# The loads of box attention moved ahead of the block that uses them

## The chip, the cores and the metric

The kernel runs on 1 core of a Trainium2 chip (trn2). The metric is the device time of one execution, in microseconds. TensorE is called PE in the profile, VectorE DVE, ScalarE ACT, GpSimd POOL, SyncE SP.

## The reference

Two layers of a pre-norm decoder on x of shape (4, 256, 128), each sublayer added to x after a layer norm of its input. In order: a linear scan, block-sparse cross attention, a mixture of 8 experts (top 2), rotary self attention with 16 heads of 8, box attention, and a chain of three 128 x 128 products with tanh. The change touches the last but one, which in the reference is this (16 heads of 64, keys and values from a context of 256 rows for each of 4 batches):

```
emb = box_relational_embedding(boxes)
g = relu(einsum('bnmd,hd->bhnm', emb, Wg) + bg)
q = (queries @ Wq.T + bq); k = (keys @ Wk.T + bk); v = (values @ Wv.T + bv)
a = einsum('bhqd,bhkd->bhqk', q, k) / sqrt(64)
mn = softmax(log(clip(g, 1e-06)) + a)
out = einsum('bhqk,bhkd->bqhd', mn, v) @ Wo.T + bo
```

The embedding holds, for each pair of boxes, sines and cosines of four logarithms: of two distances and two ratios of sizes.

## The kernel before

The sublayers are phases, one after the other, each in a block of its own with a program for each engine (`scan_phase`, `cross_phase`, `moe_phase`, `rotary_phase`, `box_phase`, `chain_phase`, called in this order by `decoder`). At the end of a block all engines meet at a barrier (in the profile, waits on PEq L1410 stand for the end of the rotary block, L1575 for that of the box block). SBUF buffers are allocated at the head of a phase and given back at its end, so the phases share the space. Ahead of the barrier the first half of the next norm is done (`norm_ahead`).

The pair features of box attention are computed in `moe_phase` beside the experts and stored to DRAM (`box_store_sync`, L479: 4 stores of 1 MB, semaphore `pairs_stored`; the waves and sums of the sizes, 3 stores, `waves_stored`).

`rotary_phase` works 16 units (4 batches, 4 groups of heads) by a plan. GpSimd clears buffers at its head (`narrow_prepare`), SyncE has no program there at all. `n.oT`, the output of the P·V products, has room for two kinds of keys; the rotary attention uses one.

`box_phase` is ordered by `box_plan`, one list that TensorE, ScalarE and VectorE all walk through, each doing its part of an item. Items: K, Q, V projections (L1680, L1684), S scores in the layout for maxima (L1692), M transposed maxima (L1697), X scores again, transposed, minus the maxima (L1703, L1708), G the pair terms g (L1724), D denominators, R their spread, P the product with V, O the output projection. For batch 0 the order is K, K, Q, Q, V, V, eight S, M, four X, then X and G in turn. Ahead of the first K TensorE waits for `wk_loaded` (semaphore at 16). The first Q is preceded by four transposes of the normed x (`norm_tensor`, L202), a few idle products that keep TensorE busy (`keep_warm`, L213), and the wait for zT, which VectorE copies from PSUM (`norm_zT_vector`, L189). VectorE's own program runs `norm_z_vector(0)`, the whole norm of the second half (`norm_vector_half`, L125 to L150) and only then the plan, where that copy stands at the first Q. ScalarE scales two tiles (L157), copies K out of PSUM (L1791), then scales two tiles of the second half. PSUM slots are two: the first Q needs the bank of the first K back.

SyncE's program in `box_phase`: four loads of the wide weights in the order wk2, wq2, wv2, wo2 (L1603), the spreading matrix (L1604), two loads of the weight rows (L1606), the wait for the stores of MoE, own sums of batch 0 (L1617, two loads), then for the units u = 0 to 7 (batch, half of the keys) ten loads each into one of two buffers (L1628 eight, L1631 two). From u = 2 on each unit waits until the G products of unit u - 2 have read the buffer (`g_ready`), and behind each odd unit the own sums of the next batch wait for all G of the present one.

Of the kernel before, what the change touches and what calls it, by code (L numbers as in the profile page):

```python
# [24 lines left out]
P = 128  # L25
# [741 lines left out]
def narrow_buffers(nc, k, ctx, sublayer, kinds):  # L767
# [4 lines left out]
    n.oT = sb("oT", [P, 2, NG, KB, S])  # L772
# [633 lines left out]
def rotary_phase(nc, k):  # L1406
# [3 lines left out]
    with ExitStack() as ctx:  # L1410
        n = narrow_buffers(nc, k, ctx, "rotary", 1)
        n.gaps = False
        block = ctx.enter_context(nc.Block())

# [128 lines left out]
def box_phase(nc, k, ins):  # L1543
    s = norm_sems(k, "box")
    prep = k.sem("box_prep")
    wk_loaded, wv_loaded, wq_loaded, wo_loaded = (k.sem(f"box_{n}_loaded") for n in ("wk", "wv", "wq", "wo"))
    sums_loaded = k.sem("box_weights_loaded")
    pairs_loaded = [k.sem(f"box_pairs_loaded_{i}") for i in range(2)]
    sums_ready = k.sem("box_sums_ready")
# [4 lines left out]
    spread_loaded = k.sem("box_spread_loaded")  # L1554
# [20 lines left out]
    with ExitStack() as ctx:  # L1575
        def sb(name, shape, dt=F32):
            return ctx.enter_context(nc.sbuf_tensor(name, shape, dt))
        wide = sb("wide", [P, WIDE_COLS])
# [4 lines left out]
        spread = sb("box_spread", [P, H, DK])  # L1583
# [5 lines left out]
        pairs = sb("box_pairs", [P, 2, NQ, P])  # L1589
        sums = sb("box_sums", [P, NQ, H * QG])  # L1590
# [9 lines left out]
        @block.sync  # L1600
        def _(sp):
            for name, ready in (("wk2", wk_loaded), ("wq2", wq_loaded), ("wv2", wv_loaded), ("wo2", wo_loaded)):
                sp.dma_start(wide[:, WIDE_AT[name]], ins["wide"][:, WIDE_AT[name]]).then_inc(ready, 16)  # L1603
            sp.dma_start(spread[:, :, :].rearrange("p h c -> p (h c)"), ins["spread"]).then_inc(spread_loaded, 16)  # L1604
            for r in range(2):
                sp.dma_start(sums[DK * r:DK * r + RPAIR, :, :], ins["wg_rows"].unsqueeze(1).broadcast_to([RPAIR, NQ, H * QG]))\  # L1606
                  .then_inc(sums_loaded, 16)
            sp.wait_ge(k.waves_stored, 16 * (FORMS + 1))
            sp.wait_ge(k.pairs_stored, 16 * B)

            def own_sums(b):
                if b >= 1:
                    sp.wait_ge(g_ready, b * KB * NG4)
                own = k.size_sums.rearrange("x (b r) g w -> x b r g w", b=B)
                for r in range(2):
                    at = DK * r + RPAIR
                    sp.dma_start(sums[at:at + ROW10, :, :], own[:, b, r]).then_inc(sums_ready, 16)  # L1617

            for u in range(B * KB):
                b, kb = u // KB, u % KB  # L1620
                if u == 0:
                    own_sums(0)
                if u >= 2:
                    sp.wait_ge(g_ready, (u - 1) * NG4)
                for r in range(2):
                    for f in range(NPAIR):
                        at = DK * r + QG * f
                        sp.dma_start(pairs[at:at + QG, u % 2, :, :], k.pairs[b, P * r:P * r + P, f, kb * P:kb * P + P]  # L1628
                                     .rearrange("(n q) m -> q n m", q=QG)).then_inc(pairs_loaded[u % 2], 16)
                    at = DK * r + RPAIR  # L1630
                    sp.dma_start(pairs[at:at + ROW10, u % 2, :, :], k.size_waves[:, b * S + kb * P:b * S + kb * P + P]  # L1631
                                 .unsqueeze(1).broadcast_to([ROW10, NQ, P])).then_inc(pairs_loaded[u % 2], 16)
                if kb == 1 and b + 1 < B:
                    own_sums(b + 1)
# [348 lines left out]
def decoder(nc, ins, out):  # L1983
    with ExitStack() as ctx:
# [38 lines left out]
        with ExitStack() as crossing:  # L2023
            n = narrow_buffers(nc, k, crossing, "cross", 2)
            s = narrow_sems(k, "cross", 2)
            scan_phase(nc, k, ins, n, s)
            cross_phase(nc, k, n, s)
        moe_phase(nc, k, ins)
        rotary_phase(nc, k)
        box_phase(nc, k, ins)  # L2030
        chain_phase(nc, k, out)

# [53 lines left out]
```

## Time and profile before

| what | us |
|---|---|
| three runs | 664.34, 664.67, 668.21 |
| their median | 664.67 |
| the profiled execution | 663.85 |
| its span, first to last instruction | 662.1 |

In the profiled execution the blocks begin at about 160.5 (MoE), 287.4 (rotary attention), 396.5 (box attention) and 646.6 us (chain). "PEclk" is the clock granted to TensorE, 1.00 for 2.4 GHz and 0.50 for 1.2 GHz. In the page's slices each digit is a fortieth of the span, 16.6 us.

### The profile page before, as it was taken

How to read it: one execution, taken by the hardware profiler on the slowest of the kernel's cores; microseconds unless marked ns; L12 is line 12 of the kernel's file. 1: busy time of each engine (PE TensorE's matmuls, PEld its weight loads, DVE VectorE, ACT ScalarE, POOL GpSimd, SP SyncE). 2: the span in 40 equal slices, each digit the busy share in tenths (PEclk: the TensorE clock that was granted, in tenths of full speed). 3: DMA queues.
4: the chain of work that ended last, by engine and by line, in shares of the span. 5: the costliest groups of instructions: out<-in, count | busy, mean ns of one | idle time of the engine just before them, and what ended most of it. 6: DMA issues, size and time to landing. Idle time of an engine off the chain costs nothing. (4 is left out here: it accounts for less than half of the span.)

```text
span 662.1 us, 11810 instructions
## 1 busy us (share of the span) xinstructions
PE 559.1 (84%) x4791; PEld 376.8 (57%) x4796; DVE 388.9 (59%) x863; ACT 276.3 (42%) x390; POOL 16.6 (3%) x20
## 2 busy tenths in 40 slices
PE   5965768895999999973679977799999999999885
PEld 3752434443577766752434536386678568667563
DVE  4466778865363694177778744836635643663444
ACT  2442645672566799215457652051133015013112
POOL 5000000000000000040000000000000000000000
PEclk9988878997999999977869997989999999999798
DMA  5000000002900004300000008202500620340001
GB/s 200 1 0 0 2 1 1 2 1 62 325 1 1 1 0 170 128 2 0 1 1 2 1 2 230 54 1 31 65 2 1 67 29 2 40 55 1 2 1 32
DMA packets 24552, 25.17 MB, mean 38 GB/s; under 512 B 2548, under 2 KB 20884, under 8 KB 24212
## 3 DMA queue, kind: packets, MB, share of 16 engines
q1 hardware_dynamic: 24212, 23.43, 15.0%
q8 instruction: 39, 0.64, 0.4%
q10 hardware_dynamic: 288, 1.00, 0.4%
q14 instruction: 13, 0.11, 0.1%
HBM read 19.00 MB, written 5.41 MB: 37 GB/s over the span
## 5 line engine op out<-in xcount | busy, mean ns | idle before, releaser
L1390 PEld LDWEIGHTS ps<-w,hidden 128*128 128x128 f32 x512 | 65.9, 192 | 28.8 <-issue 24.4
L1390 PE MATMUL ps<-w,hidden 128*128 128x128 f32 x512 | 66.4, 275 | 1.4 <-ACT hidden L1352 1.4
L1848 DVE SCALAR_TENSOR_TENSOR box_e<-ps,box_e 128x512 f32<-128x512 f32 x64 | 41.0, 685 | 44.0 <-PE ps L1724 43.7
L1379 PE MATMUL ps<-zT,w 128*128 128x512 f32 x128 | 64.8, 595 | 1.3 <-DMA w<-in_w 1.3
L1795 ACT ACTIVATE box_e<-ps 128x1024 f32<-128x1024 f32 x32 | 32.7, 1023 | 65.8 <-PE ps L1708 65.3
L1782 ACT ACTIVATE box_factors<-ps 128x512 f32<-128x512 f32 x16 | 9.6, 597 | 98.2 <-PE ps L1743 98.2
L1352 ACT ACTIVATE hidden<-ps 128x512 f32<-128x512 f32 x64 | 36.4, 597 | 32.0 <-PE ps L1379 31.9
L974 ACT ACTIVATE cross_e<-ps 128x1024 f32<-128x1024 f32 x32 | 32.7, 1024 | 30.2 <-PE ps L904 30.0
L974 ACT ACTIVATE rotary_e<-ps 128x1024 f32<-128x1024 f32 x32 | 32.8, 1024 | 26.8 <-PE ps L904 26.2
L1833 DVE TENSOR_REDUCE box_top<-ps 128x4 f32<-128x1024 f32 x32 | 38.4, 1215 | 9.1 <-PE ps L1692 8.7
L1320 DVE SCALAR_TENSOR_TENSOR x<-ps,comb,x 128x128 f32<-128x128 f32 x64 | 17.8, 344 | 43.8 <-PE ps L1390 43.7
L1063 DVE TENSOR_REDUCE rotary_top<-ps 128x4 f32<-128x1024 f32 x32 | 37.9, 1220 | 5.7 <-PE ps L886 5.0
L1063 DVE TENSOR_REDUCE cross_top<-ps 128x8 f32<-128x1024 f32 x32 | 37.6, 1221 | 5.6 <-PE ps L886 5.2
L1692 PE MATMUL ps<-box_k,box_q 64*128 64x256 f32 x256 | 35.5, 400 | 1.9 <-DVE box_top L1833 1.6
L1703 PE MATMUL ps<-box_q,box_k 64*128 64x256 f32 x256 | 35.8, 399 | 0.7 <-DVE box_top3T L1837 0.5
L1724 PE MATMUL ps<-box_sums,box_pairs 42*128 42x128 f32 x512 | 35.3, 278 | 0.9 <-DVE box_e L1848 0.9
L1724 PEld LDWEIGHTS ps<-box_sums,box_pairs 42*128 42x128 f32 x512 | 31.1, 187 | 5.5 <-issue 5.4
L1692 PEld LDWEIGHTS ps<-box_k,box_q 64*128 64x128 f32 x256 | 22.3, 186 | 16.3 <-issue 7.0
L1756 PE MATMUL ps<-box_e,box_v 128*64 128x256 f32 x256 | 30.6, 383 | 0.0
L202 PE MATMUL ps<-const,z 128*128 128x128 f32 x48 | 12.5, 382 | 15.7 <-DVE z L150 14.3
L1703 PEld LDWEIGHTS ps<-box_q,box_k 64*128 64x128 f32 x256 | 23.4, 193 | 4.1 <-ACT box_e L1795 1.2
L1756 PEld LDWEIGHTS ps<-box_e,box_v 128*64 128x64 f32 x256 | 17.6, 137 | 10.9 <-issue 3.0
(259 smaller groups left out, 957.3 us busy)
## 6 DMA issues: line engine op xcount, KB each, us to landing
pair_features<-box_feat SPq DMA_DIRECT2D x4, 1024.0 KB, 5.7
box_pairs<-pair_features SPq DMA_DIRECT2D x64, 64.0 KB
w<-in_w SPq DMA_DIRECT2D x8, 256.0 KB, 5.9
box_rows<-in_box_rows SPq DMA_DIRECT2D x1, 2048.0 KB, 8.8
wide<-in_wide SPq DMA_DIRECT2D x4, 512.0 KB, 5.6
w<-in_w SPq DMA_DIRECT2D x1, 1536.0 KB, 9.2
box_pairs<-size_waves SPq DMA_DIRECT2D x16, 80.0 KB
weights<-in_weights ACTq DMA_DIRECT2D x1, 844.0 KB, 7.4
```

What stands on the lines that cost most here:

```text
L974: act.activation(n.e[:, r % 4, :, :].rearrange("p g c -> p (g c)"), k.ps[:, bank:bank + 2, :].rearrange("p a c -> p (a c)"), ACT.Exp, scal ...
L1063: ins = dve.tensor_reduce(out, k.ps[:, bank:bank + 2, :].rearrange("p r (h a c) -> p (r h) a c", h=2, a=kinds), AX_X, ALU.max)
L1352: act.activation(h[:, e % 2, c, half(part)], k.ps[:, 4 + i % 4, :], ACT.Gelu_apprx_tanh)\
L1379: pe.matmul(k.ps[:, 4 + i % 4, :], w1[:, e, tile(c)], k.zT[:, half(part)], start=True, stop=True).then_inc(hidden_ready, 1)
L1390: mm = pe.matmul(k.ps[:, 2 * (e % 2) + t // 4, tile(t % 4)], h[:, e % 2, c, tile(t)], w2[:, e, c, :], start=(c == 0), stop=(c == FC - 1))
L1692: mm = pe.matmul(k.ps[:, bank + h % 2, j // 2 * S:j // 2 * S + S], q2[r, h // 2, tile(item[2])], k2[r, h // 2, :], start=True, stop=True)
L1703: pe.matmul(k.ps[:, bank + h % 2, j // 2 * S:j // 2 * S + S], k2[r, h // 2, tile(item[2])], q2[r, h // 2, :], start=(j < 2), stop=False, s ...
L1724: mm = pe.matmul(out[:, :, j, :], pairs[at, u % 2, NG4 * item[3] + j, :], sums[at, NG4 * item[3] + j, :], start=True, stop=True)
L1756: mm = pe.matmul(k.ps[DK * side:DK * side + DK, 6 + n % 2, c % 2 * S:c % 2 * S + S], v2[:, b % 2, kb, h, :], e[:, (KB * b + kb) % 3, h, :] ...
L1795: ins_ = act.activation(e[:, (KB * b + item[2]) % 3, 4 * item[3]:4 * item[3] + 4, :].rearrange("p (c a) q -> p a c q", a=2), k.ps[:, bank: ...
L1833: ins_ = dve.tensor_reduce(top[:, t, 4 * item[3]:4 * item[3] + 4].rearrange("p (c a) -> p a c", a=2), k.ps[:, bank:bank + 2, :].rearrange( ...
L1848: ins_ = dve.scalar_tensor_tensor(out=part, in0=k.ps[:, G_BANK + 2 * (n % 2) + r, :] .rearrange("p (h q) -> p h q", h=H), scalar=1e-6, in1 ...
```

## The change

The wide weights, the weight rows with the own sums, the pair features of the first two units and the spreading matrix get buffers that are allocated ahead of the rotary attention and live to the end of box attention (`box_ahead`). SyncE gets a program in `rotary_phase`, `load_ahead`: all loads that stood ahead of unit 2 in `box_phase`, with their two waits, in the old order. What is left in `box_phase` begins at unit 2. The output buffer `n.oT` of the rotary attention is allocated for one kind of keys and not for two (for the cross attention, which has two, its size is as before). The semaphores are the same ones, made earlier.

```diff
--- before.py
+++ after.py
@@ -769,7 +769,7 @@
         return ctx.enter_context(nc.sbuf_tensor(f"{sublayer}_{name}", shape, dt))
     n = Parts()
     n.e = sb("e", [P, 4, G, S])
-    n.oT = sb("oT", [P, 2, NG, KB, S])
+    n.oT = sb("oT", [P, 2, NG, kinds, S])
     n.full = {"q": sb("q_full", [P, NT, D]), "k": sb("k_full", [P, NT, D])}
     n.parts = {"q": sb("q_parts", [P, NT, H, SEG], BF16), "k": sb("k_parts", [P, NT, H, SEG], BF16)}
     n.q = sb("q", [P, PAIRS, T], BF16)
@@ -1403,7 +1403,7 @@
 
 
 
-def rotary_phase(nc, k):
+def rotary_phase(nc, k, ins, ahead):
     s = narrow_sems(k, "rotary", 1)
     rope_step = k.sem("rotary_rope_step")
     W = k.w
@@ -1411,6 +1411,10 @@
         n = narrow_buffers(nc, k, ctx, "rotary", 1)
         n.gaps = False
         block = ctx.enter_context(nc.Block())
+
+        @block.sync
+        def _(sp):
+            load_ahead(sp, k, ahead, ins)
 
         @block.gpsimd
         def _(pool):
@@ -1540,18 +1544,65 @@
 SLOT_USERS = {"K": "act", "Q": "dve", "V": "dve", "S": "dve", "M": "dve", "X": "act", "O": "dve"}
 
 
-def box_phase(nc, k, ins):
+def box_ahead(nc, k, ctx):
+    def sb(name, shape):
+        return ctx.enter_context(nc.sbuf_tensor(name, shape, F32))
+    w = Parts()
+    w.wide = sb("wide", [P, WIDE_COLS])
+    w.pairs = sb("box_pairs", [P, 2, NQ, P])
+    w.sums = sb("box_sums", [P, NQ, H * QG])
+    w.spread = sb("box_spread", [P, H, DK])
+    w.wide_loaded = {n: k.sem(f"box_{n}_loaded") for n in WIDE_AT}
+    w.sums_loaded = k.sem("box_weights_loaded")
+    w.sums_ready = k.sem("box_sums_ready")
+    w.spread_loaded = k.sem("box_spread_loaded")
+    w.pairs_loaded = [k.sem(f"box_pairs_loaded_{i}") for i in range(2)]
+    return w
+
+
+def load_own_sums(sp, k, w, b):
+    own = k.size_sums.rearrange("x (b r) g w -> x b r g w", b=B)
+    for r in range(2):
+        at = DK * r + RPAIR
+        sp.dma_start(w.sums[at:at + ROW10, :, :], own[:, b, r]).then_inc(w.sums_ready, 16)
+
+
+def load_pairs(sp, k, w, u):
+    b, kb = u // KB, u % KB
+    for r in range(2):
+        for f in range(NPAIR):
+            at = DK * r + QG * f
+            sp.dma_start(w.pairs[at:at + QG, u % 2, :, :], k.pairs[b, P * r:P * r + P, f, kb * P:kb * P + P]
+                         .rearrange("(n q) m -> q n m", q=QG)).then_inc(w.pairs_loaded[u % 2], 16)
+        at = DK * r + RPAIR
+        sp.dma_start(w.pairs[at:at + ROW10, u % 2, :, :], k.size_waves[:, b * S + kb * P:b * S + kb * P + P]
+                     .unsqueeze(1).broadcast_to([ROW10, NQ, P])).then_inc(w.pairs_loaded[u % 2], 16)
+
+
+def load_ahead(sp, k, w, ins):
+    for name in ("wk2", "wq2", "wv2", "wo2"):
+        sp.dma_start(w.wide[:, WIDE_AT[name]], ins["wide"][:, WIDE_AT[name]]).then_inc(w.wide_loaded[name], 16)
+    sp.dma_start(w.spread[:, :, :].rearrange("p h c -> p (h c)"), ins["spread"]).then_inc(w.spread_loaded, 16)
+    for r in range(2):
+        sp.dma_start(w.sums[DK * r:DK * r + RPAIR, :, :], ins["wg_rows"].unsqueeze(1).broadcast_to([RPAIR, NQ, H * QG]))\
+          .then_inc(w.sums_loaded, 16)
+    sp.wait_ge(k.waves_stored, 16 * (FORMS + 1))
+    sp.wait_ge(k.pairs_stored, 16 * B)
+    load_own_sums(sp, k, w, 0)
+    for u in range(2):
+        load_pairs(sp, k, w, u)
+
+
+def box_phase(nc, k, ins, ahead):
     s = norm_sems(k, "box")
     prep = k.sem("box_prep")
-    wk_loaded, wv_loaded, wq_loaded, wo_loaded = (k.sem(f"box_{n}_loaded") for n in ("wk", "wv", "wq", "wo"))
-    sums_loaded = k.sem("box_weights_loaded")
-    pairs_loaded = [k.sem(f"box_pairs_loaded_{i}") for i in range(2)]
-    sums_ready = k.sem("box_sums_ready")
+    wk_loaded, wv_loaded, wq_loaded, wo_loaded = (ahead.wide_loaded[n] for n in ("wk2", "wv2", "wq2", "wo2"))
+    sums_loaded, pairs_loaded, sums_ready, spread_loaded = (ahead.sums_loaded, ahead.pairs_loaded, ahead.sums_ready,
+                                                            ahead.spread_loaded)
     slot_ready = k.sem("box_slot_ready")
     slot_freed = {"act": k.sem("box_slot_freed_act"), "dve": k.sem("box_slot_freed_dve")}
     g_ready = k.sem("box_g_ready")
     g_used = k.sem("box_g_used")
-    spread_loaded = k.sem("box_spread_loaded")
     den_ready = k.sem("box_den_ready")
     inverse_ready = k.sem("box_inverse_ready")
     spread_ready = k.sem("box_spread_ready")
@@ -1575,19 +1626,17 @@
     with ExitStack() as ctx:
         def sb(name, shape, dt=F32):
             return ctx.enter_context(nc.sbuf_tensor(name, shape, dt))
-        wide = sb("wide", [P, WIDE_COLS])
+        wide, pairs, sums = ahead.wide, ahead.pairs, ahead.sums
         q2 = sb("box_q", [P, NC, S])
         k2 = sb("box_k", [P, NC, S])
         v2 = sb("box_v", [P, 2, KB, H, DK])
         pick = sb("box_pick", [P, HQ, HS])
-        spread = sb("box_spread", [P, H, DK])
+        spread = ahead.spread
         top = sb("box_top", [P, NT, H])
         rest = sb("box_top_rest", [P, 2, H])
         top3 = sb("box_top3", [P, KB, P], BF16)
         top3T = sb("box_top3T", [P, S], BF16)
         e = sb("box_e", [P, 3, H, S])
-        pairs = sb("box_pairs", [P, 2, NQ, P])
-        sums = sb("box_sums", [P, NQ, H * QG])
         attT = sb("box_attT", [P, NC, S])
         inverse = sb("box_inverse", [P, S])
         factors = sb("box_factors", [P, 2, 2, S])
@@ -1599,39 +1648,13 @@
 
         @block.sync
         def _(sp):
-            for name, ready in (("wk2", wk_loaded), ("wq2", wq_loaded), ("wv2", wv_loaded), ("wo2", wo_loaded)):
-                sp.dma_start(wide[:, WIDE_AT[name]], ins["wide"][:, WIDE_AT[name]]).then_inc(ready, 16)
-            sp.dma_start(spread[:, :, :].rearrange("p h c -> p (h c)"), ins["spread"]).then_inc(spread_loaded, 16)
-            for r in range(2):
-                sp.dma_start(sums[DK * r:DK * r + RPAIR, :, :], ins["wg_rows"].unsqueeze(1).broadcast_to([RPAIR, NQ, H * QG]))\
-                  .then_inc(sums_loaded, 16)
-            sp.wait_ge(k.waves_stored, 16 * (FORMS + 1))
-            sp.wait_ge(k.pairs_stored, 16 * B)
-
-            def own_sums(b):
-                if b >= 1:
+            for u in range(2, B * KB):
+                b, kb = u // KB, u % KB
+                if kb == 0:
                     sp.wait_ge(g_ready, b * KB * NG4)
-                own = k.size_sums.rearrange("x (b r) g w -> x b r g w", b=B)
-                for r in range(2):
-                    at = DK * r + RPAIR
-                    sp.dma_start(sums[at:at + ROW10, :, :], own[:, b, r]).then_inc(sums_ready, 16)
-
-            for u in range(B * KB):
-                b, kb = u // KB, u % KB
-                if u == 0:
-                    own_sums(0)
-                if u >= 2:
-                    sp.wait_ge(g_ready, (u - 1) * NG4)
-                for r in range(2):
-                    for f in range(NPAIR):
-                        at = DK * r + QG * f
-                        sp.dma_start(pairs[at:at + QG, u % 2, :, :], k.pairs[b, P * r:P * r + P, f, kb * P:kb * P + P]
-                                     .rearrange("(n q) m -> q n m", q=QG)).then_inc(pairs_loaded[u % 2], 16)
-                    at = DK * r + RPAIR
-                    sp.dma_start(pairs[at:at + ROW10, u % 2, :, :], k.size_waves[:, b * S + kb * P:b * S + kb * P + P]
-                                 .unsqueeze(1).broadcast_to([ROW10, NQ, P])).then_inc(pairs_loaded[u % 2], 16)
-                if kb == 1 and b + 1 < B:
-                    own_sums(b + 1)
+                    load_own_sums(sp, k, ahead, b)
+                sp.wait_ge(g_ready, (u - 1) * NG4)
+                load_pairs(sp, k, ahead, u)
 
         @block.gpsimd
         def _(pool):
@@ -2026,8 +2049,10 @@
             scan_phase(nc, k, ins, n, s)
             cross_phase(nc, k, n, s)
         moe_phase(nc, k, ins)
-        rotary_phase(nc, k)
-        box_phase(nc, k, ins)
+        with ExitStack() as boxes:
+            ahead = box_ahead(nc, k, boxes)
+            rotary_phase(nc, k, ins, ahead)
+            box_phase(nc, k, ins, ahead)
         chain_phase(nc, k, out)
```

## Rows read from the trace of the kernel before

**Rows 1.** The page of the profile: busy time of each engine, TensorE's slices

```profile
PE 559.1 (84%) x4791; PEld 376.8 (57%) x4796; DVE 388.9 (59%) x863; ACT 276.3 (42%) x390; POOL 16.6 (3%) x20
PE   5965768895999999973679977799999999999885
```

**Rows 2.** Windows: us, busy PE, PEld, DVE, ACT, POOL (count), PEclk, DMA share, GB/s

```profile
396.50:430.00 33.50, 24.61 (x118) 16.38 (x119) 21.57 (x43) 5.37 (x13) 0.66 (x6) 0.85 0.58 140
430.00:640.00 210.00, 202.86 (x1940) 144.50 (x1942) 108.41 (x160) 51.69 (x72) 0.00 (x0) 0.98 0.19 23
430.25:433.66 3.41, 3.41 (x20) 2.96 (x20) 0.00 (x0) 1.02 (x1) 0.00 (x0) 0.50 0.00 0
```

**Rows 3.** A wait of TensorE in box attention; landing times of the wide loads (L1603)

```profile
PE ps L1680 <- DMA wide<-in_wide: 5.0, 1, 5.0
...
DMA to landing us min/median/max: 3.9/5.6/6.9
```

**Rows 4.** Timeline, 394 to 418 us: start us, us, engine, line, what, [idle before <- what ended it]

```profile
394.34 1.16 PE L1112 MATMUL ps<-weights,zT 128*128 128x128 f32 x8 [0.69 <-ACT zT L1117]
...
396.56 1.78 SPq L1603 DMA_DIRECT2D wide<-in_wide  x4
396.57 0.88 ACT L157 ACTIVATE z<-x,shift,rstd 128x128 f32<-128x128 f32 x2 [2.29 <-PEq L1410]
...
400.54 6.58 PE L1680 MATMUL ps<-ctxT,wide 128*128 128x256 f32 x16 [5.04 <-DMA wide<-in_wide]
...
400.80 0.60 DVE L150 TENSOR_SCALAR z<-x,mv,rstd 128x128 f32<-128x128 f32 x2
...
404.36 1.57 ACT L1791 ACTIVATE box_k<-ps,weights 128x256 f32<-128x256 f32 x4 [6.91 <-PE ps L1680]
...
406.95 0.60 PE L202 MATMUL ps<-const,z 128*128 128x128 f32 x4
...
407.59 0.69 DVE L189 COPY zT<-ps 128x512 f32<-128x512 f32 x1 [6.18 <-PE ps L202]
...
408.33 3.72 PE L1680 MATMUL ps<-zT,wide 128*128 128x256 f32 x16
...
417.20 0.48 SPq L1631 DMA_DIRECT2D box_pairs<-size_waves  x1
```

**Rows 5.** Timeline behind the barrier at the end of box attention, 646 us

```profile
646.70 0.46 PE L1966 MATMUL ps<-weights 128*128 128x128 f32 x2 [0.65 <-PEq L1575]
646.70 0.60 DVE L150 TENSOR_SCALAR z<-x,mv,rstd 128x128 f32<-128x128 f32 x2 [0.33 <-PEq L1575]
```

**Rows 6.** Windows of half a microsecond, columns as in rows 2: PEclk falls, comes back

```profile
396.00:396.50 0.50, 0.00 (x0) 0.00 (x0) 0.29 (x1) 0.00 (x0) 0.00 (x0) 0.61 0.00 0
...
406.00:406.50 0.50, 0.50 (x3) 0.40 (x2) 0.00 (x0) 0.00 (x0) 0.00 (x0) 0.65 1.21 211
```

**Rows 7.** Timeline of TensorE, the first X of box attention

```profile
430.00 1.88 PE L1703 MATMUL ps<-box_q,box_k 64*128 64x256 f32 x8 [0.54 <-DVE box_top3T L1837]
```

**Rows 8.** The start of the rotary attention: one row of the timeline, two windows

```profile
289.35 1.11 PE L202 MATMUL ps<-const,z 128*128 128x128 f32 x4 [4.67 <-DVE z L150]
...
287.00:290.00 3.00, 0.65 (x3) 0.65 (x4) 2.04 (x3) 0.88 (x2) 2.54 (x2) 0.50 0.02 5
...
293.00:294.00 1.00, 1.00 (x8) 1.00 (x7) 0.44 (x1) 0.00 (x0) 1.00 (x1) 0.64 0.00 0
```

**Rows 9.** SyncE's last stores of MoE, and a window after them, columns as in rows 2

```profile
252.54 12.47 SPq L479 DMA_DIRECT2D pair_features<-box_feat  x3
...
272.00:276.00 4.00, 4.00 (x24) 2.81 (x24) 0.00 (x0) 1.19 (x2) 0.00 (x0) 1.00 0.02 4
```

**Rows 10.** Engines beside DMA traffic: a window in MoE, and VectorE's copies of Q (L1825)

```profile
172.00:176.00 4.00, 4.00 (x14) 2.09 (x14) 0.00 (x0) 2.05 (x4) 0.00 (x0) 1.00 1.18 399
...
L1825 DVE TENSOR_TENSOR box_q<-ps,weights x8: 1224/1225/1225, 410.4 to 569.7; 128x1024 f32<-128x1024 f32 x8
```

**Rows 11.** DMA queues: the one that fetches instructions

```profile
q8 instruction: 39, 0.64, 0.4%
```

## Prediction

> **What bounds the kernel now.** I read the page first [rows 1]. TensorE is busy 559.1 of 662.1 us, more than any other engine, and the row of slices shows where it is not: among others in slices 24 to 26, 381 to 430 us, three 7s between stretches of 9s. Box attention begins in their midst. The windows then split box attention in two [rows 2]. From 430 to 640 us TensorE is busy 202.86 of 210 us: whatever reaches 430 earlier ends earlier by as much, since the loops behind it are TensorE's own. From 396.5 to 430 it is busy 24.61 of 33.5 us. So the stretch in which the change works is one that has room, and what is saved there is carried to the end by a saturated engine. The table of waits names one DMA that TensorE waited for in box attention [rows 3]: the first quarter of the wide weights (wk2), 5.0 us, once. The time to landing of these four loads is 3.9 us at least; wk2 is the first of them. The timeline shows the place [rows 4]: TensorE ends the rotary attention at 395.5 (394.34 + 1.16), SyncE issues wk2 at 396.56, and 3.98 us later, at 400.54, the first K projection starts.
>
> **The wait that goes.** In the new kernel wk2 is in place since some 292 us, and TensorE starts on K when the barrier between the two blocks opens. ScalarE's first instruction starts at 396.57 [rows 4], and after the next barrier TensorE's first matmul stands at the same instant as VectorE's first instruction, 646.70 [rows 5]. So K starts at 396.6 instead of 400.54: 3.9 us earlier.
>
> **What is late next, without regard to the clock.** Behind K come four transposes of z, VectorE's copy to zT, and the Q projections. From the rows: transposes 406.95 to copy 407.59 is 0.64 us, copy to Q at 408.33 is 0.74 us [rows 4]. The 16 Q matmuls take 3.72 us at full clock [rows 4], and K's 16 have the same shape. The transposes start 0.17 us before the modelled end of K (406.95 against 400.54 + 6.58 = 407.12), so K takes 3.55 us to the next instruction, 0.222 us for each matmul. K would be through at 400.15 and the copy could be at 400.80. But VectorE is then not free: in its program the whole norm of the second half stands ahead of the copy, and its last two instructions run from 400.80 to 401.40 [rows 4]. The copy is at 401.45, Q at 402.19. Q moves by 408.33 - 402.19 = 6.1 us. That is the most that this stretch can give; beyond it VectorE's norm is the bound. ScalarE doesn't enter: its two copies of K take 1.57 us each, against 1.78 us of matmuls for each, and the second one ends near 402, two microseconds before the second Q projection wants its bank.
>
> **The clock.** K does not run at full clock before: the granted clock falls to half within the half microsecond 396.0 to 396.5 and is whole again only in 406.0 to 406.5 [rows 6]. It fell some 0.6 us after the last matmul of the rotary attention, and that is before 396.6: TensorE's work up to there is untouched by the change, so in an execution like this one K starts at half clock, 1.2 GHz. How soon it comes back I take from three restarts: X at 430.00 with full clock at 433.66, 3.7 us [rows 2, 7]; the rotary attention's first transposes at 289.35 with full clock at 293.7 (0.64 in the window 293 to 294), 4.4 us [rows 8]; K itself, from 400.54 to 406.35 (0.65 in the window 406.0 to 406.5), 5.8 us [rows 6]. At half clock a K matmul takes 0.437 us: from 400.54 to the transposes at 406.95 are 6.41 us, the last 0.6 of them at full clock, in which 2.7 matmuls fit, so 13.3 had 5.81 us. A restart that needs r us at half ends K at 396.6 + 3.55 + r x (1 - 0.222 / 0.437) = 400.15 + 0.49 r. For r = 3.7 that is 401.96, the copy at 402.60, Q at 403.34: 5.0 us earlier. For r = 4.4 it is 4.6 us, for 5.8 it is 3.9 us, and for r = 0 it is the 6.1 us from above. I take r = 3.5 (K through at 401.87, Q at 403.25), so 5.1 us, a little under the quickest of the three: the new K starts one microsecond after the last matmul and not five, and is dense work from its first instruction.
> The Trainium skill (TensorE: Matmul & The Clock Gate, the section on HAM oscillation) puts low clock at a burst's start down to the DMA wait ahead of the burst; by it, with the wait gone, K runs at 2.4 GHz and the gain is 6.1 us. The trace of this kernel disagrees in so far as the clock was down before most of that wait had passed. It is a rival below.
>
> **What is added to the rotary attention.** All 29 transfers are moved, and none is new: 4 of wide, spread, 2 of weight rows, 2 of own sums, 16 of pairs, 4 of waves. SyncE issues them from 396.56 to 417.7 [rows 4], 21.1 us, so from 287.4 to about 308.5 in the new kernel. SyncE has no program of its own in that block, which lasts until 396.5, so 88 us are left. The two waits moved with them are met on arrival: the last stores of pair features are issued by 265.0 (252.54 + 12.47) and the traffic has died down to 4 GB/s in 272 to 276 [rows 9]. So no order to another engine is late, and the barrier isn't held up. The traffic itself, 4.7 MB (140 GB/s over 33.5 us [rows 2]), falls in a stretch with next to none (5 GB/s in 287 to 290 [rows 8]). Does it slow the engines' work? In 172 to 176 us the DMA engines are all busy at 399 GB/s and TensorE is busy 4.00 of 4.00 us; VectorE's copy of Q takes 1224 to 1225 ns in all eight cases, the first two in the middle of the traffic of 410 to 413 us, the rest mostly clear of it [rows 10]. So I put it at 0, above bounded by 0.7 us and below by 0 (nothing is taken out of the rotary attention, and where the traffic leaves box attention the same rows show that it cost no engine anything). What is left is instruction fetches, at 1.1 us each on average (0.4% of 16 x 662.1 us over 39 packets [rows 11]), of which one on the chain might come late by part of its own length.
> The smaller edits come to 0. The output buffer of the rotary attention is halved, but what ScalarE writes there is not. In the box block SyncE now starts with the wait for the eighth G, own sums of batch 1, then the loads of the third and fourth buffers: the same order and the same semaphores as before. Nothing else reads an address that matters.
>
> **The sum.** -3.9 (start of K), -1.1 to -1.2 (what K takes less, after the bound by VectorE and a late clock), 0 for the rotary attention: -5.1 us. The profiled execution took 663.85 us (span 662.1, 1.75 around it), so 658.75. The three runs have a median of 664.67; with the profiled one the middle of four is 664.51, 0.66 above it. Forecast: 659.4 us, a change of 0.8%. A measurement of this kernel can tell about 1% from no change, which is 6.6 us here: the likeliest verdict is "within 1%".
>
> **Rivals.**
> A. The clock never falls between the two blocks: 6.1 us, 658.4. For it: the pause is 1.1 us, not 5.0. Against it: the fall at 396.1 to 396.5.
> B. The later clock changes with the shift. Half clock in 430.25 to 433.66 covers the start of the X matmuls with TensorE busy all 3.41 us [rows 2]; it costs 3.41 / 2 = 1.7 us. The clock fell there a quarter of a microsecond behind the start of the first X at 430.00 [rows 7], after a stretch in which TensorE mostly waited for VectorE's maxima. That stretch stays, but whether and where the clock falls in it may change. Without it: 5.1 to 6.1 plus 1.7, 6.8 to 7.8 us, 657.7 to 656.7. The same price with the other sign, one more such stretch elsewhere: 3.4 us, 661.1.
> C. K runs at half clock nearly to its end, as before (r = 5.8): 3.9 us, 660.6. For it: the recovery there took 5.8 us; against it: the two other restarts took less.
> D. Slower. At the start of the rotary attention's block each engine branches to new instructions, and 16 KB of fetches stand in 287 to 290 (5 GB/s x 3 us) [rows 8]. If a fetch has to wait until the weights queued ahead of it are through (2.1 MB of wide, 0.5 of spread, 0.5 of rows at the 399 GB/s of rows 10, 7.9 us), that stall sits on a chain of VectorE and TensorE with little slack: -5.1 + 7.9 = +2.8, 667.3. It decides against the change from a stall of 5.1 us on; over 1% slower it takes 11.8. Against it: MoE's window in rows 10 lies under loads of the same kind, and TensorE isn't starved there; box attention's start has the same loads and the same branch, and VectorE starts at once and runs its norm through to 401.40 [rows 4].
> The Trainium skill (Runtime: NRT & Kernel Launch, instruction fetch mechanics) says that a taken branch out of what is prefetched forces a fetch by DMA before the engine goes on. That this happens at block starts fits the fetches seen there; that it stalls by more than about a microsecond no row shows.
> E. Nothing is gained, because something else that I overlook opens at 400 us: 664.5.
>
> **How the numbers follow.** Forecast with its neighbourhood (4.4 to 5.7 us) 0.42; A 0.20; B with the good sign 0.19, with the bad one 0.04; C 0.09; D 0.03; E 0.03. Over 1% faster needs 6.6 us: B with the good sign and a corner of A, 0.22. Slower by over 1% is only the far end of D and an upset elsewhere, 0.02. The rest, 0.76, is within 1%. Range: at the fast end B on top of A, 664.5 - 7.8 = 656.7; at the slow end C with one more half-clock stretch, 660.6 + 1.7 = 662.3.
>
> **What would show it.** After: no transfer issued between 396 and 420 us; the first K matmul at 396.6; the copy to zT at 401.4 to 402.6; Q at 402.2 to 403.3; X at about 425; the end at about 657. The last of the 29 issues by 309 us. The rotary attention from 287.4 to 395.5 as long as before. The forecast is wrong in its main term if K does not start by 397; in the second if Q is not earlier by more than K; in the third if the rotary attention lasts over 1 us longer; and in the carrying to the end if the gain at Q is not the gain of the span, in which case the granted clock behind 420 us is where to look.

## The result, and the profile after

The changed kernel takes 661.5 us (median of 20 runs, 660.3 to 665.33), the kernel before 666.68 (20 runs, 663.67 to 669.64): 5.2 us less by the medians. The ratio of the times is 0.9938, with a 95% interval of 0.9921 to 0.9954, so 0.5 to 0.8% faster. Of the four times that stood ahead of the prediction, three (663.85, 664.34 and 664.67) lie at the quick end of what the kernel before does, and one (668.21) at the slow end.

The page of the changed kernel, busy time and slices as in [rows 1]:

```profile
span 660.4 us, 11815 instructions
...
PE 562.5 (85%) x4796; PEld 377.8 (57%) x4796; DVE 388.8 (59%) x863; ACT 276.3 (42%) x390; POOL 16.6 (3%) x20
...
PE   5964778895999999975778988799999999999784
...
PEclk9988878997899999978759998989999999999897
DMA  5000000002900004336000000002200500220001
GB/s 200 1 0 0 2 1 1 1 2 62 327 1 1 1 0 170 128 126 160 1 1 1 2 2 0 1 1 45 51 1 1 94 1 2 52 43 1 2 1 32
```

The DMA engines now work in slices 18 and 19, at the head of the rotary attention, and are idle where box attention begins (slices 24 to 26). SyncE's timeline says the same: the first and the last of the 29 moved issues of the new kernel.

```profile
289.85 2.16 SPq L1584 DMA_DIRECT2D wide<-in_wide  x4
...
308.53 0.45 SPq L1578 DMA_DIRECT2D box_pairs<-size_waves  x1
```

The place of the change in the timeline of the changed kernel (times from the span's start; box attention begins at 399.10), to be read beside [rows 4]; the third line is K, the last but one Q, the last the first X:

```profile
396.88 1.16 PE L1112 MATMUL ps<-weights,zT 128*128 128x128 f32 x8 [0.69 <-ACT zT L1117]
...
399.12 0.88 ACT L157 ACTIVATE z<-x,shift,rstd 128x128 f32<-128x128 f32 x2 [2.29 <-PEq L1410]
...
399.14 5.27 PE L1703 MATMUL ps<-ctxT,wide 128*128 128x256 f32 x16 [1.10 <-PEq L1410]
...
402.72 1.57 ACT L1814 ACTIVATE box_k<-ps,weights 128x256 f32<-128x256 f32 x4 [2.72 <-PE ps L1703]
...
403.35 0.60 DVE L150 TENSOR_SCALAR z<-x,mv,rstd 128x128 f32<-128x128 f32 x2
...
404.24 0.60 PE L202 MATMUL ps<-const,z 128*128 128x128 f32 x4
...
404.88 0.69 DVE L189 COPY zT<-ps 128x512 f32<-128x512 f32 x1 [0.93 <-PE ps L202]
...
405.63 3.72 PE L1703 MATMUL ps<-zT,wide 128*128 128x256 f32 x16
...
427.39 2.08 PE L1726 MATMUL ps<-box_q,box_k 64*128 64x256 f32 x8 [0.54 <-DVE box_top3T L1860]
```

K starts with the first instructions of the other engines and waits for no DMA: the 1.10 us in its brackets are the pause at the barrier. Q starts 6.53 us after the block, against 408.33 - 396.55 = 11.78 before: 5.25 us earlier. X comes 28.29 us after the block's start (before 33.45): 5.16. And the next block begins with

```profile
643.95 0.46 PE L1989 MATMUL ps<-weights 128*128 128x128 f32 x2 [0.65 <-PEq L1626]
```

which is 244.85 us after the start of box attention, before 250.15 [rows 5]: 5.30 us. At the end of the block as much is gained as at Q, though the stretches of half clock behind Q have moved on the way (told with the failed steps below).

The clock around K, in windows of half a microsecond (us, busy PE, PEld, DVE, ACT, POOL, PEclk, DMA share, GB/s), to be read beside [rows 6]:

```profile
398.50:399.00 0.50, 0.00 (x0) 0.00 (x0) 0.34 (x1) 0.00 (x0) 0.00 (x0) 0.92 0.00 0
402.00:402.50 0.50, 0.50 (x3) 0.40 (x2) 0.43 (x3) 0.00 (x0) 0.00 (x0) 0.67 0.00 0
```

It was full until some 0.2 us before K's start and came back about 3.2 us after it (0.67 in the second window: full clock in its last third). So K ran its first 3.2 us at 1.2 GHz, not 5.8.

The two profiled executions differ by only 1.7 us all the same (span 660.4 against 662.1). The blocks show where the rest is. Ahead of MoE's first load: 160.46 us before, 160.20 after, -0.3. From MoE's first load to the rotary attention: 126.95 us before, 129.65 after, +2.7. The rotary attention: 109.14 and 109.25, +0.1. Box attention -5.3. From the chain's first matmul to the store of the result: 11.71 and 12.78, +1.1. The change edits neither MoE nor the chain. What differs there is the granted clock. These are windows of the kernel before: the first experts, the last part of box attention (used further down), and the whole chain,

```profile
164.00:170.00 6.00, 4.95 (x15) 2.22 (x16) 2.56 (x14) 3.04 (x6) 0.00 (x0) 1.00 0.96 305
621.39:628.22 6.83, 5.86 (x56) 2.76 (x60) 0.92 (x2) 0.00 (x0) 0.00 (x0) 0.50 0.01 2
646.70:658.41 11.71, 7.73 (x35) 4.68 (x36) 6.91 (x28) 3.90 (x9) 0.00 (x0) 0.85 0.00 0
```

and of the changed one, first experts and chain:

```profile
164.00:170.00 6.00, 5.21 (x6) 2.19 (x7) 2.35 (x13) 1.19 (x2) 0.00 (x0) 0.50 0.94 302
643.95:656.73 12.78, 7.67 (x36) 5.20 (x36) 6.90 (x28) 3.91 (x9) 0.00 (x0) 0.80 0.00 0
```

The profiles of the experiments below tell the two apart. MoE's 126.95 us is the exception: all eleven other profiles, three of them of kernels in which K still waits for wk2, have 128.7 to 129.7. So those 2.7 us are not the change's; the profile from which the forecast was made had a quick MoE. The chain's 1.1 us come with the change: without further edits to TensorE's work it takes 11.7 us in both profiles in which K waits for wk2 (the kernel before, all but wk2 ahead), and 12.78 in all four in which K does not (the changed kernel twice, only wk2 ahead, wide loaded three times). One of each, all but wk2 ahead and then the changed kernel again:

```profile
648.90:660.61 11.71, 7.98 (x36) 4.66 (x36) 6.91 (x28) 3.90 (x9) 0.00 (x0) 0.85 0.00 0
```

```profile
643.78:656.56 12.78, 7.67 (x36) 5.23 (x36) 6.90 (x28) 3.91 (x9) 0.00 (x0) 0.79 0.00 0
```

So by the blocks the change is worth 5.3 - 1.1 = 4.2 us. Why half clock covers more of the chain's work when box attention begins without the wait was not tried.

### The profile page after: what moved, and what is told of

It reads as the page before. It is cut to its first block and busy times, and to the rows that moved or that the text cites. A ratio compares the mean times of both kernels' runs of the same rounds, so it can differ in the third digit from the quotient of the medians.

```text
span 660.4 us, 11815 instructions
## 1 busy us (share of the span) xinstructions
PE 562.5 (85%) x4796; PEld 377.8 (57%) x4796; DVE 388.8 (59%) x863; ACT 276.3 (42%) x390; POOL 16.6 (3%) x20
## 5 line engine op out<-in xcount | busy, mean ns | idle before, releaser
L1379 PE MATMUL ps<-zT,w 128*128 128x512 f32 x128 | 67.5, 618 | 1.3 <-DMA w<-in_w 1.3
L1379 PEld LDWEIGHTS ps<-zT,w 128*128 128x128 f32 x128 | 20.9, 200 | 7.0 <-issue 6.7
```

The costliest lines, as they stand in the source:

```text
L1379: pe.matmul(k.ps[:, 4 + i % 4, :], w1[:, e, tile(c)], k.zT[:, half(part)], start=True, stop=True).then_inc(hidden_ready, 1)
```

## The experiments

Times counted "from the block" start at GpSimd's first instruction of box attention. Each kernel ran beside the kernel before on the same chip; three batches of them, in which the kernel before had medians of 666.51 (29 runs), 667.36 (25) and 666.74 (23). The changed kernel itself was in the first of them alone, so kernels of the other two are compared with it through the kernel before. An interval is 0.3 to 0.8% wide, 2 to 5 us, so two rows that lie 2 us apart are not told apart by their times. K, Q, X and the block are read from one profile each.

| kernel | K, Q, X from the block | block | median (runs) | ratio to before (95%) |
|---|---|---|---|---|
| before, profile | 3.99, 11.78, 33.45 | 250.15 | | |
| changed | 0.04, 6.53, 28.29 | 244.85 | 661.5 (20) | 0.9938 (0.9921 to 0.9954) |
| changed, again | 0.04, 6.35, 28.11 | 244.53 | 662.27 (12) | 0.9948 (0.9924 to 0.9971) |
| only wk2 ahead | 0.04, 6.64, 28.36 | 245.17 | 662.25 (12) | 0.9941 (0.9914 to 0.9968) |
| all but wk2 ahead | 3.77, 11.69, 33.37 | 250.14 | 666.65 (12) | 1.0018 (0.9996 to 1.0039) |
| idle products at the barrier | 0.04, 5.51, 27.18 | 240.91 | 659.91 (6) | 0.9894 (0.9856 to 0.9931) |
| z transposed inside K | 0.04, 5.69, 27.45 | 244.19 | 659.2 (9) | 0.9887 (0.9853 to 0.992) |
| wide loaded three times | 0.04, 6.49, 28.26 | 244.80 | 662.5 (10) | 0.993 (0.9904 to 0.9956) |
| idle products ahead of X | 0.04, 6.34, 28.01 | 240.48 | 659.65 (7) | 0.989 (0.9853 to 0.9928) |
| all three | 0.05, 4.01, 25.79 | 238.24 | 656.24 (6) | 0.9854 (0.982 to 0.9887) |
| before, idle products in the wait | 4.07, 9.01, 30.67 | 247.46 | 662.04 (12) | 0.9944 (0.9914 to 0.9974) |
| the same, and ahead of X | 3.96, 8.90, 30.58 | 244.70 | 662.98 (10) | 0.9946 (0.9918 to 0.9974) |

**The changed kernel again.**

> The changed kernel itself, as the measure for the others. Counted from the first instruction of box attention: K at 0.04 us, Q at 6.5 us if the clock comes back in 3.2 us, 5.6 us if it never fell; the block of box attention 5 us shorter than before (250.1 us). The run's time: 4 to 6 us less than the kernel before, moved by up to 2.5 us to either side by the clock in MoE and in the chain, which the change doesn't touch.

Q is at 6.35, the block 5.6 us shorter, the time 4.2 us less by the medians. This run, not the first one, is the measure for the kernels of its own batch.

**Which of the 29 loads matter.** First only wk2 was moved:

```diff
 def load_ahead(sp, k, w, ins):
-    for name in ("wk2", "wq2", "wv2", "wo2"):
-        sp.dma_start(w.wide[:, WIDE_AT[name]], ...)
+    sp.dma_start(w.wide[:, WIDE_AT["wk2"]], ...)
...
         @block.sync    # box_phase
         def _(sp):
+            load_rest(sp, k, ahead, ins)
             for u in range(2, B * KB):
```

> Only wk2 is loaded during the rotary attention; the other 28 transfers stand in box attention again. Theory (one wait is the whole gain): K at 0.04 us, Q at 6.5 us from the block's start, time 4 to 6 us below the kernel before, the same as the full change within 1 us. Rival (the other loads matter too, by their traffic beside K or by landing late): Q later than 7.5 us, gain 2 to 3 us below that of the full change.

Then all but wk2:

```diff
-    for name in ("wk2", "wq2", "wv2", "wo2"):
+    for name in ("wq2", "wv2", "wo2"):
...
         @block.sync    # box_phase
         def _(sp):
+            sp.dma_start(wide[:, WIDE_AT["wk2"]], ...).then_inc(wk_loaded, 16)
             for u in range(2, B * KB):
```

> All is loaded ahead except wk2, which SyncE issues at the start of box attention. Theory: K waits for it again, some 3 to 4 us (alone in the queues it may land a little sooner than the 3.98 us of before), Q at 10.5 to 11.8 us, time within 1.5 us of the kernel before. Rival (the traffic taken away gives a good part): 3 us or more below the kernel before.

One load of 512 KB ahead gives what all 29 give, by the medians (662.25 against 662.27 us) and by Q (6.64 against 6.35 and 6.53). The other 28 without that one give nothing (666.65 against 666.51; by the interval at most 0.3 us). In the timeline of TensorE with all but wk2 ahead, box attention beginning at 398.76,

```profile
402.53 6.71 PE L1704 MATMUL ps<-ctxT,wide 128*128 128x256 f32 x16 [4.83 <-DMA wide<-in_wide]
409.07 0.60 PE L202 MATMUL ps<-const,z 128*128 128x128 f32 x4
```

K waits as before, 3.77 us from the block instead of 3.99, although nothing else is in the queues, and then runs at half clock as before: 6.54 us to the transposes. The rival, that the traffic in box attention cost something by itself, falls. This kernel also has the other allocation and the halved output buffer, so they are worth nothing either.

**What of the gain is the clock.** Idle products behind the last matmul of the rotary attention:

```diff
             narrow_tensor(pe, k, n, s, 1, second_half, W["wo1"])
             project_tensor(pe, k, s, n.att, W["wo1"])
+            keep_warm(pe, k, 3, 5)
```

> The changed kernel with three idle products of 512 columns on TensorE behind the last product of the rotary attention, to keep it at work while VectorE adds to x. Theory (the K projections lose about 1 us to a clock that fell in the pause; behind it VectorE's norm is the bound): granted clock 1.00 through K, K in 3.6 us, the copy to zT right after VectorE's last norm instruction, at 4.9 us, Q at 5.6 us instead of 6.5, 0.9 us less than the changed kernel. Rival (the pause is not what lowers the clock): K at half clock as before, 5.3 us, no gain, or 0.3 us lost at the barrier.

The timeline of this kernel, box attention beginning at 402.30 (L213 are the idle products, the two L1704 of PE are K and Q):

```profile
401.07 0.81 PE L213 MATMUL ps<-minus,identb 128*128 128x512 bf16 x3
402.30 0.20 POOL L1662 MEMSET box_pick<- 128x128 f32 x1 [101.55 <-POOLq L1410]
402.34 3.69 PE L1704 MATMUL ps<-ctxT,wide 128*128 128x256 f32 x16 [0.45 <-PEq L1410]
...
407.07 0.68 DVE L189 COPY zT<-ps 128x512 f32<-128x512 f32 x1
...
407.81 3.72 PE L1704 MATMUL ps<-zT,wide 128*128 128x256 f32 x16 [0.48 <-DVE zT L189]
```

The pause is 0.45 us instead of 1.10, K is at full clock (3.69 us for its 16 matmuls, against 5.27), and the copy is at 4.77 us from the block. Here TensorE's transposes were done at 406.47 and VectorE copied only at 407.07, with no idle time ahead of it: its norm is the bound, as the prediction had it. Q is at 5.51 (expected 5.6), 0.84 us before that of the changed kernel run again. The whole block is 3.6 us shorter, though, and the run 2.4 us by the medians of 6 and 12 runs. The other 2.8 us of the block come from later clock, about which below.

The same from the other side, in the kernel before, with every load where it was:

```diff
             project_tensor(pe, k, s, n.att, W["wo1"])
+            keep_warm(pe, k, 3, 5)
...
                 if item == ("K", 0, 0):
+                    keep_warm(pe, k, 17)
                     pe.wait_ge(wk_loaded, 16)
```

> The kernel before, all loads where they were, with three idle products behind the rotary attention and 17 while TensorE waits for wk2. It parts the gain into its two terms. Theory (3.9 us are the wait, 1.3 us are the clock that the wait cost): K at 4.0 to 4.2 us from the block's start, granted clock 1.00 through K, K in 3.6 us, Q at 9.0 to 9.3 us (before 11.8, full change 6.4 to 6.5), so 2.6 us off, 2 to 3 us off the run's time. Rival (the recovery of the clock has nothing to do with the pause): K again in 6.4 us, Q at 11.8, no gain.

The timeline of it, box attention beginning at 400.91:

```profile
399.69 0.81 PE L213 MATMUL ps<-minus,identb 128*128 128x512 bf16 x3
400.92 1.79 SPq L1604 DMA_DIRECT2D wide<-in_wide  x4
400.95 3.83 PE L213 MATMUL ps<-minus,identb 128*128 128x512 bf16 x17 [0.45 <-PEq L1410]
...
404.98 3.72 PE L1682 MATMUL ps<-ctxT,wide 128*128 128x256 f32 x16 [0.19 <-DMA wide<-in_wide]
...
408.53 0.60 PE L202 MATMUL ps<-const,z 128*128 128x128 f32 x4
...
409.17 0.69 DVE L189 COPY zT<-ps 128x512 f32<-128x512 f32 x1 [3.40 <-PE ps L202]
...
409.92 3.72 PE L1682 MATMUL ps<-zT,wide 128*128 128x256 f32 x16
```

K waits its 4.07 us, then takes 3.55 us to the transposes instead of 6.41, and Q comes at 9.01. This edit fills the pause at the barrier and the wait behind it, so what it shows is both together: the half clock that they left was worth 2.8 us of Q, beside the wait's own 3.9. The changed kernel, which takes the wait away and leaves the pause, got 3.95 and 1.3 of the 2.8. The remaining 1.5 are the pause's; of them VectorE's norm lets 0.8 be had (Q at 5.51 above). Idle products alone, without moving one load, bring 4.7 us by the medians, 1.7 to 5.7 by the interval. Q and the block explain 2.8 and 2.7; whether there is more behind the median is not shown.

**What bounds Q then.** The four transposes of z between the two K projections, the four idle products ahead of Q left out, and VectorE's copy ahead of the chain of small instructions (the Newton steps of a reciprocal root) of its norm:

```diff
+                elif item == ("K", 0, 1):
+                    norm_tensor(pe, k, s, 0, NORM_BANK)
...
-                    norm_tensor(pe, k, s, 0, NORM_BANK)
-                    keep_warm(pe, k, 4)
                     wait_zT(pe, s, 0)
...
             norm_z_vector(dve, k, s, 0)
-            norm_vector_half(dve, k, s, 1)
+            norm_stats(dve, k, s, 1)
+            norm_zT_vector(dve, k, s, NORM_BANK)
+            norm_root(dve, k, s, 1)
+            norm_z_vector(dve, k, s, 1)
```

> The changed kernel with the four transposes of z moved between the two K projections, and VectorE's copy to zT moved ahead of the chain of small instructions of the second norm. Theory (behind K the way to Q is 0.6 us of transposes, 0.7 of copy, and VectorE's norm): all of it now lies beside K, Q starts when K ends, 5.2 to 5.9 us from the block's start against 6.4 to 6.5, 0.6 to 1.2 us less at X. Rival (VectorE's norm, now later, is what V and S wait for): Q early, but X at 28.1 us or later, no gain.

Q at 5.69 and X at 27.45, 0.7 us earlier than in the changed kernel again, inside the expected 0.6 to 1.2. The later norm of the second half isn't waited for. The median lies 8.2 us under the kernel before, the changed kernel's 4.2; of those 4 us X accounts for 0.7, and of that the block keeps only 0.3 (244.19 against 244.53). In this profile the chain is back at 11.72 us, another 1.1. The rest is not accounted for.

**Whether the loads cost the rotary attention anything.** The four wide loads run three times:

```diff
+    for _ in range(2):
+        for name in ("wk2", "wq2", "wv2", "wo2"):
+            sp.dma_start(w.wide[:, WIDE_AT[name]], ...).then_inc(w.extra, 16)
+        sp.wait_ge(w.extra, 64 * (_ + 1))
     for name in ("wk2", "wq2", "wv2", "wo2"):
```

> The changed kernel, but the four wide loads run three times one after the other at the start of the rotary attention, 4.2 MB more in 13 us more. Theory (the traffic costs the rotary attention nothing): its block 108.7 to 109.3 us if the clock falls where it fell there, its vector and scalar instructions as long as before, the run's time that of the changed kernel within 1 us. Rival (instruction fetches or SBUF accesses wait behind the loads): the block 1 us longer or more, and a gap in its first 25 us that was not there.

The window of the whole rotary attention before (1 GB/s), changed (44) and with the extra loads (83), columns as above:

```profile
287.41:396.55 109.14, 82.46 (x910) 46.26 (x911) 76.53 (x152) 60.17 (x76) 7.47 (x5) 0.86 0.01 1
```

```profile
289.85:399.10 109.25, 83.15 (x911) 46.49 (x911) 76.48 (x152) 60.16 (x76) 7.47 (x6) 0.86 0.16 44
```

```profile
293.35:402.58 109.23, 82.82 (x910) 46.40 (x911) 76.49 (x152) 60.17 (x76) 7.47 (x6) 0.86 0.27 83
```

109.14, 109.25 and 109.23 us; VectorE busy 76.53, 76.48, 76.49; ScalarE 60.17, 60.16, 60.17. 4.7 MB in the first 19 us of the block, or 8.9 MB in the first 39, leave no mark on it, and the rival that fetches of instructions would wait behind loads falls. The block is not always 109 us long, but that is not the loads: in the twelve profiles it takes either 108.7 to 109.3 us or 111.1 to 111.2, and the longer time stands with all loads ahead (all three edits, 111.08) as with none (idle products in the wait, 111.15).

**The lull ahead of X.** Ten idle products in it:

```diff
                 elif kind == "M":
+                    if b == 0:
+                        keep_warm(pe, k, 10)
                     pe.wait_ge(max_split, b + 1)
```

> The changed kernel with ten idle products ahead of the transposes of the maxima of batch 0, where TensorE waits 2.4 us for VectorE. Theory (that lull is what lowers the clock for the first X products, 6.8 us of it in the changed kernel): granted clock 1.00 from K's recovery on through X, X at 28.1 to 28.3 us as before, and the block of box attention 1.7 to 3.4 us shorter than in the changed kernel (244.5). Rival (idle products don't hold it, or the time is given back to another wait): half clock at 27 to 34 us from the block's start again, or the block no shorter.

Windows of the changed kernel over the start of X and over the last part of box attention,

```profile
423.00:437.00 14.00, 11.07 (x88) 8.70 (x90) 3.45 (x7) 4.91 (x5) 0.00 (x0) 0.76 0.00 1
600.00:644.00 44.00, 38.27 (x429) 28.76 (x425) 18.62 (x45) 10.58 (x12) 0.00 (x0) 0.96 0.01 2
```

and of this one, with TensorE's timeline ahead of X:

```profile
423.00:437.00 14.00, 12.97 (x135) 9.74 (x135) 5.27 (x11) 6.14 (x6) 0.00 (x0) 1.00 0.00 1
437.00:600.00 163.00, 160.07 (x1472) 112.30 (x1468) 89.67 (x117) 36.02 (x55) 0.00 (x0) 1.00 0.18 30
600.00:639.50 39.50, 33.77 (x405) 25.91 (x401) 18.32 (x45) 9.55 (x11) 0.00 (x0) 1.00 0.01 1
```

```profile
424.26 2.11 PE L213 MATMUL ps<-minus,identb 128*128 128x512 bf16 x9 [0.42 <-DVE box_top L1858]
426.21 0.28 PE L1722 MATMUL ps<-identb,box_top 128*128 128x128 bf16 x2
427.02 1.13 PE L1728 MATMUL ps<-box_q,box_k 64*128 64x256 f32 x8 [0.54 <-DVE box_top3T L1862]
```

X starts where it started (28.01; one record of the ten idle products is missing), and the clock is 1.00 through it. The block is 4.05 us shorter than that of the changed kernel again (expected 1.7 to 3.4). More came than that one lull can give: a half-clock stretch near 620 us, which the changed kernel has in

```profile
426.22:433.05 6.83, 6.03 (x32) 4.83 (x34) 0.40 (x2) 2.01 (x2) 0.00 (x0) 0.50 0.01 2
620.80:624.20 3.40, 3.36 (x32) 1.59 (x36) 0.00 (x0) 0.00 (x0) 0.00 (x0) 0.50 0.02 5
```

(its second line; the first is X), is absent here, and so it is with the idle products at the barrier. The edit doesn't reach that place except by moving it in time. Why the clock stays up there was not tried. The median, 659.65 us, is 7.7 under the kernel before.

**All three edits together.**

> The changed kernel with all three: idle products behind the rotary attention, the transposes of z inside K, and idle products in the lull ahead of X. Theory (three independent terms): Q at 4.2 to 4.5 us, X at 26 us, no half clock between the end of the rotary attention and 600 us, the block of box attention about 240 us, the run's time 4 us below the changed kernel, 9 us below the kernel before. Rival (the terms hide each other): no better than with the idle products behind the rotary attention alone, 6.6 us below the kernel before.

In the timeline Q (the last line, cut off by the end of the window) follows K with no pause, 4.01 us from the block (400.00):

```profile
400.05 1.97 PE L1703 MATMUL ps<-ctxT,wide 128*128 128x256 f32 x8 [0.45 <-PEq L1410]
...
401.85 0.60 PE L202 MATMUL ps<-const,z 128*128 128x128 f32 x4
...
402.28 1.89 PE L1703 MATMUL ps<-ctxT,wide 128*128 128x256 f32 x8
...
402.55 0.69 DVE L189 COPY zT<-ps 128x512 f32<-128x512 f32 x1 [0.71 <-PE ps L202]
...
404.01 2.30 PE L1703 MATMUL ps<-zT,wide 128*128 128x256 f32 x9
```

X is at 25.79, the block 238.24, the clock whole from the end of the rotary attention to the end of box attention. All of this is a little more than was expected. The time is 656.24 us, 11.1 us under the kernel before; the ratio's interval (0.982 to 0.9887) lies clear of the changed kernel's in both measurements (from 0.9921 on). It has the lowest median here, over 6 runs; its interval still overlaps those of each edit alone (from 0.9853 or 0.9856 on).

**How much of that needs the moved load.** The kernel before with the idle products in the wait and in the lull:

> As the one with idle products in the wait for wk2, and ten more in the lull ahead of the first X. It asks what of the best version is the clock and what is the moved loads. Theory (terms add): Q at 9.0 to 9.3, no half clock up to 600 us, block of box attention 243 to 244.5 us (before 250.1), time 5 to 7 us below the kernel before, with no load moved. Rival (the idle products only help where the wait is gone): block over 247 us.

The block is 244.70 us long (243 to 244.5 expected), 5.4 less than before, with no half clock up to 600. The time is 662.98 us, 3.8 under the kernel before (1.7 to 5.5 by the interval) where 5 to 7 were expected, and not better than without the products in the lull (662.04). Part of the miss is the chain, which takes 12.56 us in this profile and 11.70 in that of the kernel without those products: what the clock gives in one block it can take back in the next. What does stand: Q at 8.90 and X at 30.58 remain 4.8 to 4.9 us behind the version with all three edits. Part of that is the moved load, and part the transposes inside K.

## Why the prediction was right in part, and what failed

These of its steps held:

- The wait: 3.9 us predicted, 3.95 measured at K (3.99 against 0.04 from the block), and shown to be the one load by the two kernels that split the change.
- The clock at K: K does start at half clock, although the wait is gone. The recovery was put at 3.5 us and took 3.2 here; in the five other profiles with the pause of 1.10 us the clock was whole again 2.8 to 3.8 us after K's start. Q was forecast 5.1 us earlier and came 5.25 earlier. The Trainium skill (TensorE: Matmul & The Clock Gate, HAM oscillation) has the clock fall in the DMA wait ahead of a burst. The runs agree in part: with the wait gone 1.3 us of clock came back at Q; but a pause of 1.10 us at the barrier, with no DMA in it, was followed by half clock too, which cost another 1.5.
- VectorE's norm as the next bound: the copy to zT at 4.9 us from the block was the predicted limit, 4.77 was measured once K ran at full clock.
- The rotary attention: 0 predicted, 0.1 us measured (109.25 against 109.14), 0 with 4.2 MB more. Rival D is out.

Three steps failed. The first is what the prediction took a measurement to be able to tell: "about 1% from no change, which is 6.6 us here". From it came "within 1%" as the likeliest outcome by far (0.76), as if 0.8% less, the forecast itself, were no change. With 20 runs of each kernel the interval is 0.33% wide, a third of that, and 0.62% less stands clear of 1. A forecast of 0.8% less, with 3.9 us as the least that its mechanism gives, was a forecast of "faster", and that is what it should have been called.

The second is the base of the sum. It said "the middle of four is 664.51" and put 659.4 on it. The kernel before has a median of 666.68 over 20 runs and spreads from 663.67 to 669.64; the middle of the four was 2.2 us too low, and the profile under it had the quick MoE. The absolute time came out 2.1 us too low for that, and the range held 661.5 only by 0.8 us.

The third is the carrying to the end by a saturated engine, -5.1 at Q and so -5.1 at the end. At the end of the block it holds (5.25 and 5.30), by two shifts that cancel: the half clock at X lasted 6.8 us instead of 3.4 [rows 2], and the one near 620 us 3.4 instead of 6.8 (windows above). So rival B came with both signs at once, which the prediction did not foresee. In the chain, about which it says nothing, 1.1 us were lost again. The blocks therefore give 4.2 us, not 5.1. The first measurement says 5.2 (3.1 to 5.3 by the interval), its repetition 4.2 (1.9 to 5.1), and the kernel with only wk2 ahead 4.3: that the forecast difference of 5.1 met the first of them so closely is partly luck.

## What to carry to other kernels

When a block opens on a weight load, ask which one load the first matmul needs: moving that one ahead gave the whole gain of moving 29, and the loads cost nothing measurable beside the work where they went. Price a wait of TensorE twice, once as time and once as the clock that it leaves behind, here 3.9 and 1.3 us. Look at short pauses too: three idle products over the barrier or ten in a lull shortened the block by 3.6 and 4.1 us more. Compare blocks and not spans when two profiled executions are laid side by side, and look in further profiles whether a block that was not edited moves with the change, as the chain does, or by itself, as MoE does. Take the base of a forecast from many runs, not from the middle of a few, and the smallest change that can be told from the width of the interval.

## What was not expected of the hardware

A pause of 1.10 us at the barrier, behind products that had stood idle for 0.69 us themselves, went with K at 1.2 GHz from its start in both profiles of the changed kernel. In those with only wk2 ahead and with the transposes inside K the clock fell 0.2 and 0.4 us after K's start. With the pause at 0.45 us it stayed at 2.4. With K begun 4 us earlier in its block, the later half clock lay in other places, and the unedited chain behind it ran 1.1 us longer. The same source lines in MoE ran 6 us more at half clock in one profiled execution than in the other, and the kernel before, unchanged, spread over 6 us in 20 runs. How much of that spread is the clock's was not tried.
